# A residual block of two quantized 3x3 convolutions: shared products one chunk ahead, shared sums made at the result's place, and 69 nested chunks in place of 61

## The chip, the cores and the metric

The kernel runs on the 8 cores of one Trainium2 chip. Each core has TensorE (PE, matrix products into PSUM, with PEld, its weight loads), VectorE (DVE), ScalarE (ACT), GpSimd (POOL) and SyncE (SP, which here issues most DMA transfers), an on-chip memory (SBUF) of 128 partitions, and 16 DMA engines. The metric is the device time of the slowest core in microseconds; a kernel's time is the median of its runs.

## The reference

```python
def _quant_ste(x, bits):                 # symmetric, one scale per tensor
    n = float(2 ** (bits - 1) - 1)
    s = jnp.max(jnp.abs(x)) + 1e-12
    xq = jnp.round(x / s * n) / n * s
...
identity = x                             # (32, 128, 56, 56)
out = _qconv(x, w1)                      # quantize both, 3x3 convolution, padding 1
out = _bn(out, gamma1, beta1)            # mean and variance over batch, rows, columns
out = jax.nn.relu(out)
out = _qconv(out, w2)
out = _bn(out, gamma2, beta2)
out = out + identity
return jax.nn.relu(out)
```

Each stage needs a number of the whole tensor before the next can begin: the range of x, then mean, variance and top of the first convolution's result, then mean and variance of the second's.

## The kernel before

Every core does the first convolution in full for all 32 images (it needs the statistics of all 128 channels), and the second for its own 16 output channels. Channels lie on the 128 partitions. `ring` holds 16 slots of one image each (3136 floats per partition); the first 15 hold images, the last one, slot SLOTS, is scratch during the first convolution and takes an image after it.

1. Range of x (0 to 163 us). SP loads all 32 images, VectorE finds the range (L700), TensorE waits.
2. First convolution (165 to 469 us). 128 chunks: image p of 32, chunk c of 4, g = 4p + c. A chunk is 7 pairs of output rows, 28 x 2 columns. The products are made with fewer multiplications than direct: pairs of rows share a product, and, in a nested chunk, pairs of columns too. `shared` products are those that several outputs need, `own` products those of one output each.
   - ACT rounds image p + 1 into `q` (`quantize`, L584, two halves). VectorE adds pairs of its rows into `u` (`add_half`, L755), GpSimd adds pairs of its columns into `v12` (`add_cols`, L390) and, for nested chunks, into `v12_odd` (`add_cols_odd`, L398, two buffers). A half of `u` or `v12` is overwritten only after both shared products of the image before have read it (`half_free`).
   - TensorE makes the shared products of chunk g (L466 to L507) into `shared_psum` (two buffers, g % 2): 3 matmuls of 392 columns from `u` and 2 of 196 from `v12`, in nested chunks 2 more of 196 from `v12_odd`. Then the own products (L508 to L525) into `own_psum` (two buffers), which waits for `combined` of chunk g - 2: 8 matmuls of 196 and 6 of 392 in a plain chunk, 16 of 196 in a nested one.
   - ACT copies the shared products to `shared` in scratch slot SLOTS (L607, two buffers). GpSimd adds them up (L409): one row of sums in a plain chunk (392 elements), two in a nested one (784). VectorE adds own products and shared sums into the result in the image's ring slot (`combine`, L779), and counts a finished chunk's statistics (`count`, L786, twice 392 elements); `aggregate` (L800) once per image.
   - SP stores the first 17 images to `y_spill` (`y1_d`) and loads the next images into the freed slots.
   - NESTED lists the nested chunks: c = 0 and c = 2 of images 1 to 31, without (31, 2): 61 of 128.
   - ACT measures chunks 0 and 1 of the last image (`measure`, L594) for VectorE's sake.
3. Second convolution (476 to 565 us), over r = 0 to 31. r = 0 to 14 are the images still in ring slots; r = 15 is loaded back into slot SLOTS, in pieces, as scratch comes free; r = 16 to 31 are loaded back into slots as these are read (L359 to L369). ACT (L629) and VectorE (L881) rescale and round, TensorE multiplies (L551). In the same queue, behind, SP loads `x_own`, the core's part of x for the residual.
4. Statistics of the second result, then scale, add, ReLU (VectorE L911, ACT L638) and the store of `out` (SP L379).

What slot SLOTS holds in stage 2 is laid out by `small`: `shared` 2 x 6 x 196 = 2352 floats, `v12` 420, `v12_odd` 224 (KEPT is the end of these, 2996), then `sets` with the statistics (137, to 3133). PE, ACT, POOL and DVE each have one program of their own, written out by hand, in order; all waits are semaphores.

## Time and profile before

| | |
|---|---|
| Median of 3 runs | 596.8 us (596.0 to 596.84) |
| Profiled execution | 594.81 us |
| its span on the slowest core (core 2) | 593.0 us (cores: 589.3 to 593.0) |
| TensorE busy in the span | 396.9 us (67%), 4314 matmuls |
| VectorE | 509.9 us (86%) |
| ScalarE | 269.6 us (45%) |
| GpSimd | 286.5 us (48%) |
| DMA | 148.33 MB, mean 250 GB/s |

A profile shows one execution on its slowest core. An engine's busy time is the sum of its instructions' times; an instruction that waits inside, for something that no semaphore shows, counts as busy.

### The profile page before, as it was taken

The numbers are of one execution on the slowest core, as the hardware profiler recorded it, in microseconds if no ns is written. First come the engines' busy times: TensorE is split into PE (matmuls) and PEld (weight loads), VectorE is DVE, ScalarE is ACT, GpSimd is POOL, SyncE is SP. The second block draws the span as 40 slices with busy tenths as digits, with TensorE's granted clock in tenths as the row PEclk, the third lists the DMA queues.
The fourth block names the chain that finished last, engine by engine and source line by source line (L and its number), as shares of the span: only waits on it lengthen the run. The fifth ranks groups of instructions, "written<-read, shape, count | busy, mean of one in ns | idle before, by whom it ended". The sixth has DMA issues, their size and how long they took to land.

```text
span 593.0 us, 10756 instructions; the slowest of 8 cores (589.3 to 593.0 us)
## 1 busy us (share of the span) xinstructions
PE 396.9 (67%) x4314; PEld 303.2 (51%) x4314; DVE 509.9 (86%) x836; ACT 269.6 (45%) x254; POOL 286.5 (48%) x268
## 2 busy tenths in 40 slices
PE   0000000000699999999999999999999997887610
PEld 0000000000367877888787778878777675565400
DVE  1189998677989999999999999999999986786484
ACT  0000000000056666575666657566665485676455
POOL 4000000000069999999999999999999500000000
PEclk9999999999999999999999999999999999999965
DMA  8999999999705999999999980000000399999988
GB/s 246 333 341 344 343 340 347 342 339 334 250 15 197 279 312 336 315 349 320 348 322 333 327 281 2 1 2 1 1 2 2 75 317 338 338 341 341 337 323 292
DMA packets 18481, 148.33 MB, mean 250 GB/s; under 512 B 2176, under 2 KB 3712, under 8 KB 8064
## 3 DMA queue, kind: packets, MB, share of 16 engines
q1 hardware_dynamic: 17568, 146.26, 73.8%
q10 hardware_dynamic: 864, 1.39, 0.9%
q8 instruction: 34, 0.56, 0.4%
q14 instruction: 15, 0.12, 0.1%
HBM read 113.92 MB, written 33.72 MB: 249 GB/s over the span
## 4 chain that ended last, share of the span: by engine, by line
DVE 53%; DMA 22%; issue 12%; PE 8%; ACT 3%; SPq 0%; POOL 0%; ACTq 0%; DVEq 0%
DVE ring L786 17%; DVE ring L779 15%; DMA ring<-x 11%; DVE ring L700 9%; DMA ring<-y_spill 7%; PE psum L551 6%; DVE u L755 6%; DMA ring<-gamma_rows 4%; ACT ring L638 2%; DVE by_image L800 1%; PE psum L450 1%; ACT q L629 1%; DVE by_image L779 1%; DVE taps_and_x L911 1%; DVE q L766 0%
## 5 line engine op out<-in xcount | busy, mean ns | idle before, releaser
L409 POOL TENSOR_TENSOR ring<-ring 128x392 f32<-128x392 f32 (+1 forms) x128 | 188.2, 1471 | 24.4 <-ACT ring L607 15.7
L584 ACT ACTIVATE q<-ring,numbers 128x1680 uint16<-128x1680 f32 (+1 forms) x62 | 105.5, 1702 | 119.4 <-DVE numbers L743 119.4
L517 PE MATMUL psum<-q,taps_and_x 128*128 128x196 f16 x1512 | 153.6, 249 | 0.1
L607 ACT COPY ring<-psum 128x588 f32<-128x588 f32 (+1 forms) x128 | 92.7, 724 | 111.3 <-PE psum L505 66.8
L390 POOL TENSOR_TENSOR ring<-q 128x420 f16<-128x420 f16 (+1 forms) x65 | 59.8, 920 | 159.5 <-DVE q L766 159.5
L517 PEld LDWEIGHTS psum<-q,taps_and_x 128*128 128x128 f16 x1512 | 132.9, 96 | 0.3 <-DVE by_image L779 0.3
L786 DVE BATCH_NORM_STATS2 ring<-ring 128x6 f32<-128x392 f32 x252 | 129.2, 551 | 0.1
L779 DVE CUSTOM_DVE_ANT_0 ring<-psum,ring 128x784 f32<-128x784 f32 x128 | 122.4, 956 | 2.0 <-POOL ring L409 1.9
L700 DVE TENSOR_REDUCE ring<-ring 128x1 f32<-128x3136 f32 x29 | 97.8, 3414 | 14.5 <-DMA ring<-x 14.5
L450 PE MATMUL psum<-w_t 128*128 128x384 f16 x92 | 18.9, 349 | 110.2 <-DVE ring L737 109.6
L470 PE MATMUL psum<-u,taps_and_x 128*128 128x392 f16 x256 | 86.2, 337 | 0.2 <-DVE u L755 0.2
L551 PE MATMUL psum<-q,w_t 128*32 128x392 f16 x1536 | 72.5, 342 | 16.5 <-issue 13.1
L470 PE MATMUL psum<-q,taps_and_x 128*128 128x392 f16 x268 | 79.7, 338 | 0.0
L629 ACT ACTIVATE q<-ring,numbers 128x1568 uint16<-128x1568 f32 x32 | 57.9, 1813 | 33.0 <-PE psum L551 23.9
L551 PEld LDWEIGHTS psum<-q,w_t 128*32 128x32 f16 x1536 | 52.7, 96 | 36.3 <-issue 24.1
L450 PEld LDWEIGHTS psum<-w_t 128*128 128x128 f16 x92 | 8.6, 103 | 119.9 <-issue 110.5
L755 DVE TENSOR_TENSOR u<-q 128x812 f16<-128x812 f16 (+1 forms) x65 | 63.7, 980 | 0.1
L881 DVE TENSOR_SCALAR q<-ring,numbers 128x1568 uint16<-128x1568 f32 x32 | 35.1, 1100 | 25.1 <-PE psum L551 17.0
L468 PE MATMUL psum<-q,taps_and_x 128*128 128x392 f16 x134 | 45.3, 338 | 0.0
L468 PE MATMUL psum<-u,taps_and_x 128*128 128x392 f16 x128 | 43.1, 337 | 0.0
L499 PE MATMUL psum<-ring,taps_and_x 128*128 128x196 f16 x256 | 42.2, 246 | 0.0
L499 PEld LDWEIGHTS psum<-ring,taps_and_x 128*128 128x128 f16 x256 | 24.5, 96 | 21.5
(104 smaller groups left out, 284.2 us busy)
## 6 DMA issues: line engine op xcount, KB each, us to landing
ring<-x SPq DMA_DIRECT2D x46, 1568.0 KB, 35.8
y_spill<-ring SPq DMA_DIRECT2D x17, 1568.0 KB, 15.0
ring<-y_spill SPq DMA_DIRECT2D x15, 1568.0 KB, 26.2
ring<-x SPq DMA_DIRECT2D x12, 392.0 KB, 25.7
ring<-x_own SPq DMA_DIRECT2D x3, 1568.0 KB, 41.0
out<-ring SPq DMA_DIRECT2D x12, 392.0 KB, 4.8
ring<-y_spill SPq DMA_DIRECT2D x2, 784.0 KB, 9.0
ring<-w ACTq DMA_DIRECT2D x2, 576.0 KB, 20.8
```

What stands on the lines that cost most here:

```text
L409: nc.gpsimd.tensor_tensor(here[:, 0:2 * rows].rearrange("p (r k) n -> p r k n", k=2), here[:, 2:4].rearrange("p (r k) n -> p r k n", r=1). ...
L468: return pe.matmul(out, weights, crossed, start=start, stop=stop)
L470: return pe.matmul(out, weights, both, start=start, stop=stop)
L499: mm = pe.matmul(shared_psum[:, g % 2, 2], w1_t[:, 5 * k + 1, :], v12[:, half, at + k:at + k + CP, :], start=(k == 0), stop=(k == 1))
L517: mm = pe.matmul(bank, w1_t[:, ODD_ROW * row + 5 * k + weight, :], rows(c, row + 2 * k)[:, :, AT_COL[at_col]:AT_COL[at_col] + W2], start=( ...
L551: mm = pe.matmul(psum[32 * row:32 * row + 32, r % Y2_BANKS, 0:N2], w2_t[:, ky, dx, :, :].rearrange("p k o -> p (k o)"), q[:, r % 2, first: ...
L584: nc.scalar.activation(pixels(p, lo, hi), pixels_in(p, lo, hi), ACT.Identity, bias=v("raised"), scale=v("x_steps")).then_inc(q_ready, 1)
L607: nc.scalar.copy(shared[:, g % 2, 2:2 + parts], shared_psum[:, g % 2, 0:parts]).then_inc(shared_out, 1)
L700: nc.vector.tensor_reduce(x_max[:, a:a + 1], ring[:, a % SLOTS, :], AX.X, ALU.max, apply_absolute_value=True).then_inc(range_found, 1)
L755: nc.vector.tensor_tensor(u[:, h, lo:hi, :], q[:, p % 2, first + 2 * lo:first + 2 * hi - 1:2, :], q[:, p % 2, first + 1 + 2 * lo:first + 2 ...
L779: nc.vector.tensor_tensor_reduce(y1_chunk(g), own_psum[:, g % 2], shared[:, g % 2, 0:4], 1.0, LOWEST, ALU.add, ALU.max, tops[:, g:g + 1]). ...
L786: op = nc.vector.bn_stats(stats[:, p % 2, 2 * c + e, :], y1_chunk(g)[:, 2 * e:2 * e + 2, :])
```

## The change

Four things, none of which alters what is computed:

- TensorE's order. `make_shared(g)` and `make_own(g)` are now functions, and the order is shared(0), then shared(g + 1), own(g) for each g: before, it was shared(g), own(g). The wait for `first_ready` and `q_ready` moves to the own products. A new semaphore `rows_done` tells when the three matmuls from `u` are done.
- The sums' place. ACT copies the two parts from `u` straight into the result's place in the image's ring slot (`y1_chunk(g)[:, 2:4]`), after `rows_done`; for image 0 this waits until all of it is rounded. A second copy brings the one or two parts from `v12` into a small `cols` (2 x 2 x 196 floats) in slot SLOTS, once GpSimd has summed chunk g - 2. GpSimd sums in place, and `combine` reads and writes the same place.
- Slot SLOTS. Scratch shrinks from 3133 to 1565 floats (UNUSED). SP loads the 1571 floats behind UNUSED of image r = 15 in stage 2, when the last image of x is on its way, and the rest in two pieces at the stage's end.
- Nested chunks. Chunk 1 of images 1, 5, ..., 29 becomes nested: 69 instead of 61. GpSimd's `add_cols_odd` runs for both chunks of a half. VectorE's `add_half` comes after chunks 0 and 2 instead of 1 and 3, and ACT's first two measurements come one chunk later.

```diff
@@ -39,7 +39,7 @@
 CN = CP * W
 CN2 = CP * W2
-NESTED = [(p, c) for p in range(1, B) for c in (0, 2) if (p, c) != (B - 1, 2)]
+NESTED = [(p, c) for p in range(1, B) for c in range(CH) if (c % 2 == 0 or (c == 1 and p % 4 == 1)) and (p, c) != (B - 1, 2)]
 BY_ACT = (0, 1)
 COUNTED = B * CH - len(BY_ACT)
 HALVES = ((0, 30), (30, H))
@@ -149,7 +149,7 @@
-        shared = small(2 * 6 * CN2).rearrange("p (g k n) -> p g k n", g=2, k=6)
+        cols = small(2 * 2 * CN2).rearrange("p (g r n) -> p g r n", g=2, r=2)
         v12 = small(PAIRS // 2 * W2 + W2, F16).rearrange("p (h r b) -> p h r b", h=2, b=W2)
         v12_odd = small((CP + 1) * W2, F16).rearrange("p (f r b) -> p f r b", f=2, b=W2)
@@ -163,6 +163,7 @@
         free = 2 * CH * 2 * 6 + 3
         sums = sets[:, free:free + 2 * len(BY_ACT)]
         squares = sets[:, free + 2 * len(BY_ACT):free + 3 * len(BY_ACT)]
+        UNUSED = used[0]
         early = ring[:, SLOTS - 1, :]
         w_raw = early[:, 0:9 * P].rearrange("p (t o) -> p t o", t=9)
@@ -170,7 +171,7 @@
         g21, g01 = (early[:, (10 + 3 * k) * P:(13 + 3 * k) * P] for k in range(2))
-        w2_raw = ring[:, SLOTS, 6 * CN2:6 * CN2 + 9 * P]
+        w2_raw = ring[:, SLOTS, UNUSED:UNUSED + 9 * P]
         w_own = early[:, 16 * P:16 * P + 9 * OC].rearrange("p (t o) -> p t o", t=9)
         TAPS = 23
@@ -239,6 +240,7 @@
         v12_odd_ready = sem("v12_odd_ready")
         first_ready = sem("first_ready")
         u_ready = sem("u_ready")
+        rows_done = sem("rows_done")
         shared_done = sem("shared_done")
         own_done = sem("own_done")
         shared_out = sem("shared_out")
@@ -299,6 +301,11 @@
             return z_rows(r).bitcast(U16)[:, :, 1:1 + W].rearrange("p (i e) (k b) -> p e k i b", e=2, k=2)[:, e]
+        def y1_chunk(g):
+
+            p, c = divmod(g, CH)
+            return ring[:, slot_b(p), :].rearrange("p (x c n) -> p x c n", x=4, c=CH)[:, :, c, :]
+
         def halves_before(p):
             return 2 * (p - 1), len(FIRST) + 2 * (p - 1)
@@ -342,19 +349,18 @@
                 if p > 0:
                     next_x(p - 1)
             next_x(B - SLOTS - 1)
+            sp.dma_start(ring[:, SLOTS, UNUSED:HW], y1_d[:, place_at(SLOTS), UNUSED:HW]).then_inc(x_loaded[SLOTS], 16)
             sp.dma_start(x_held, x_own[:, TAPS * P // 2:(XE - 1) * N2]).then_inc(early_loaded, 16)
             sp.wait_ge(shared_done, B * CH)
             sp.dma_start(ident, diagonal).then_inc(ident_loaded, 16)
             sp.dma_start(same_place, same_channel).then_inc(par_loaded[2], 16)
             sp.dma_start(x_last, x_own[:, (XE - 1) * N2:XE * N2]).then_inc(early_loaded, 16)
-            sp.wait_ge(combined, B * CH - 1)
-            sp.dma_start(ring[:, SLOTS, 0:6 * CN2], y1_d[:, place_at(SLOTS), 0:6 * CN2]).then_inc(x_loaded[SLOTS], 16)
             sp.wait_ge(own_done, B * CH)
             sp.dma_start(x_early, x_own[:, 0:TAPS * P // 2]).then_inc(early_loaded, 16)
             sp.wait_ge(combined, B * CH)
-            sp.dma_start(ring[:, SLOTS, 6 * CN2:KEPT], y1_d[:, place_at(SLOTS), 6 * CN2:KEPT]).then_inc(x_loaded[SLOTS], 16)
+            sp.dma_start(ring[:, SLOTS, 0:KEPT], y1_d[:, place_at(SLOTS), 0:KEPT]).then_inc(x_loaded[SLOTS], 16)
             sp.wait_ge(aggregated, B)
-            sp.dma_start(ring[:, SLOTS, KEPT:HW], y1_d[:, place_at(SLOTS), KEPT:HW]).then_inc(x_loaded[SLOTS], 16)
+            sp.dma_start(ring[:, SLOTS, KEPT:UNUSED], y1_d[:, place_at(SLOTS), KEPT:UNUSED]).then_inc(x_loaded[SLOTS], 16)
             for r in range(SLOTS + 1, B):
                 j = SLOT_C[r]
@@ -404,19 +410,20 @@
             for g in range(B * CH):
                 p, c = divmod(g, CH)
                 pool.wait_ge(shared_out, g + 1)
-                here = shared[:, g % 2]
+                here = y1_chunk(g)
                 rows = 2 if (p, c) in NESTED else 1
                 nc.gpsimd.tensor_tensor(here[:, 0:2 * rows].rearrange("p (r k) n -> p r k n", k=2),
                                         here[:, 2:4].rearrange("p (r k) n -> p r k n", r=1).broadcast_to([P, rows, 2, CN2]),
-                                        here[:, 4:4 + rows].rearrange("p (r k) n -> p r k n", k=1).broadcast_to([P, rows, 2, CN2]),
+                                        cols[:, g % 2, 0:rows].rearrange("p (r k) n -> p r k n", k=1).broadcast_to([P, rows, 2, CN2]),
                                         ALU.add).then_inc(summed, 1)
                 if c % 2 == 1 and p + 1 < B:
                     h = c // 2
                     pool.wait_ge(q_ready, halves_before(p + 1)[0] + h + 1)
                     pool.wait_ge(shared_done, half_free(p + 1, h))
                     add_cols(p + 1, h, 0, PAIRS // 2 + 1)
-                    if (p + 1, c - 1) in NESTED:
-                        add_cols_odd(p + 1, c - 1)
+                    for near in (c - 1, c):
+                        if (p + 1, near) in NESTED:
+                            add_cols_odd(p + 1, near)
             pool.wait_ge(measured, len(BY_ACT))
             for k in range(len(BY_ACT)):
                 own_set = last_sets[:, 3 * k:3 * k + 3]
@@ -460,69 +467,79 @@
             pe.wait_ge(first_ready, 1)
             stay_warm(1)
...
+            def taps_of(out, weights, lines, kx, start, stop):
+
+                if kx == 1:
+                    crossed = lines[:, :, 0:2 * HELD].rearrange("p i (k b) -> p k i b", k=2)[:, ::-1, :, 0:W2]
+                    return pe.matmul(out, weights, crossed, start=start, stop=stop)
+                both = lines[:, :, kx // 2:kx // 2 + W].rearrange("p i (k b) -> p k i b", k=2)
+                return pe.matmul(out, weights, both, start=start, stop=stop)
+
+            def make_shared(g):
+
+                p, c = divmod(g, CH)
+                half, at = c // 2, (c % 2) * CP
+                if p == 0 and c < len(FIRST):
+                    pe.wait_ge(u_ready, c + 1)
+                elif p > 0 and c % 2 == 0:
+                    pe.wait_ge(u_ready, halves_before(p)[1] + half + 1)
+                if g >= 2:
+                    pe.wait_ge(shared_out, g - 1)
+                for kx in range(3):
+                    mm = taps_of(shared_psum[:, g % 2, 0:2], w1_t[:, SHARED_ROW + kx, :],
+                                 u[:, half, at:at + CP, :], kx, kx == 0, kx == 2)
+                mm.then_inc(rows_done, 1)
+                if p == 0 and c < len(FIRST):
+                    pe.wait_ge(v12_ready, c + 1)
+                elif p > 0 and c % 2 == 0:
+                    pe.wait_ge(v12_ready, halves_before(p)[1] + half + 1)
+                for k in range(2):
+                    mm = pe.matmul(shared_psum[:, g % 2, 2], w1_t[:, 5 * k + 1, :],
+                                   v12[:, half, at + k:at + k + CP, :], start=(k == 0), stop=(k == 1))
+                if (p, c) in NESTED:
+                    f = NESTED.index((p, c))
+                    pe.wait_ge(v12_odd_ready, f + 1)
+                    for k in range(2):
+                        mm = pe.matmul(shared_psum[:, g % 2, 3], w1_t[:, ODD_ROW + 5 * k + 1, :],
+                                       v12_odd[:, f % 2, k:k + CP, :], start=(k == 0), stop=(k == 1))
+                mm.then_inc(shared_done, 1)
+
+            def make_own(g):
+
+                p, c = divmod(g, CH)
+
+                def rows(d):
                     first = 2 * c * CP + d
                     return q[:, p % 2, first:first + 2 * CP - 1:2, :]
...
+                if p == 0 and c < len(FIRST):
+                    pe.wait_ge(first_ready, c + 1)
+                elif p > 0 and c < 2:
+                    pe.wait_ge(q_ready, halves_before(p)[0] + c + 1)
+                if g >= 2:
+                    pe.wait_ge(combined, g - 1)
+                for row in range(2):
+                    if row == 0 or (p, c) in NESTED:
+                        for col in range(2):
+                            bank = own_psum[:, g % 2, 2 * row + 1 - col]
+
+                            for n, (weight, at_col) in enumerate((((0, 0), (3, 2)), ((4, 1), (2, 3)))[col]):
+                                for k in range(2):
+                                    mm = pe.matmul(bank, w1_t[:, ODD_ROW * row + 5 * k + weight, :],
+                                                   rows(row + 2 * k)[:, :, AT_COL[at_col]:AT_COL[at_col] + W2],
+                                                   start=(n == 0 and k == 0), stop=(n == 1 and k == 1))
+                    else:
                         for k in range(2):
...
+                            for kx in range(3):
+                                mm = taps_of(own_psum[:, g % 2, 2:4], w1_t[:, ODD_ROW + 5 * k + kx, :],
+                                             rows(1 + 2 * k), kx, k == 0 and kx == 0, k == 1 and kx == 2)
+                mm.then_inc(own_done, 1)
+
+            make_shared(0)
+            for g in range(B * CH):
+                if g + 1 < B * CH:
+                    make_shared(g + 1)
+                make_own(g)
             pe.wait_ge(shared_out, B * CH)
             stay_warm(6)
@@ -600,20 +617,24 @@
             for p in range(B):
                 for c in range(CH):
                     g = p * CH + c
+                    act.wait_ge(rows_done, g + 1)
+                    if p == 0:
+                        act.wait_ge(first_ready, len(FIRST))
+                    nc.scalar.copy(y1_chunk(g)[:, 2:4], shared_psum[:, g % 2, 0:2])
                     act.wait_ge(shared_done, g + 1)
                     if g >= 2:
-                        act.wait_ge(combined, g - 1)
-                    parts = 4 if (p, c) in NESTED else 3
-                    nc.scalar.copy(shared[:, g % 2, 2:2 + parts], shared_psum[:, g % 2, 0:parts]).then_inc(shared_out, 1)
+                        act.wait_ge(summed, g - 1)
+                    rows = 2 if (p, c) in NESTED else 1
+                    nc.scalar.copy(cols[:, g % 2, 0:rows], shared_psum[:, g % 2, 2:2 + rows]).then_inc(shared_out, 1)
                     if p == 0 and c == 0:
                         quantize(1, 1)
                     elif p > 0 and c < 2 and p + 1 < B:
                         quantize(p + 1, c)
-                    elif p == B - 1 and c == 1:
+                    elif p == B - 1 and c == 2:
                         act.wait_ge(own_done, (B - 1) * CH)
                         act.wait_ge(pivot_ready, 1)
                         measure(0, 0)
-                    elif p == B - 1 and c == 2:
+                    elif p == B - 1 and c == 3:
                         measure(1, 0)
             measure(0, 1).then_inc(measured, 1)
             measure(1, 1).then_inc(measured, 1)
@@ -768,15 +789,10 @@
                 dve.wait_ge(first_ready, k + 1)
                 add_rows(0, *FIRST_PAIRS[k])
-            def y1_chunk(g):
-
-                p, c = divmod(g, CH)
-                return ring[:, slot_b(p), :].rearrange("p (x c n) -> p x c n", x=4, c=CH)[:, :, c, :]
-
             def combine(g):
                 dve.wait_ge(own_done, g + 1)
                 dve.wait_ge(summed, g + 1)
-                nc.vector.tensor_tensor_reduce(y1_chunk(g), own_psum[:, g % 2], shared[:, g % 2, 0:4],
+                nc.vector.tensor_tensor_reduce(y1_chunk(g), own_psum[:, g % 2], y1_chunk(g),
                                                1.0, LOWEST, ALU.add, ALU.max, tops[:, g:g + 1]).then_inc(combined, 1)
             def count(g):
@@ -831,7 +847,7 @@
                     aggregate(p - 1)
                     if p == B - 1:
                         aggregate_others()
-                if c % 2 == 1 and p + 1 < B:
+                if c % 2 == 0 and p + 1 < B:
                     add_half(p + 1, c // 2)
                 if c == 0 and UNITS <= p < UNITS + 4:
```

## Rows read from the trace of the kernel before

**Rows 1.** The page's chain, by engine; then busy time by engine, clock, DMA share, GB/s

```profile
DVE 53%; DMA 22%; issue 12%; PE 8%; ACT 3%; SPq 0%; POOL 0%; ACTq 0%; DVEq 0%
...
165.00:468.60 303.60, 303.37 (x2678) 240.28 (x2678) 301.40 (x612) 190.73 (x197) 277.81 (x254) 1.00 0.56 183
```

**Rows 2.** Timeline, PE, chunks 57 to 59: start us, us, engine, line

```profile
300.44 0.33 PE L470 MATMUL psum<-u,taps_and_x 128*128 128x392 f16 x1
...
302.90 0.33 PE L470 MATMUL psum<-u,taps_and_x 128*128 128x392 f16 x1
...
303.76 1.57 PE L517 MATMUL psum<-q,taps_and_x 128*128 128x196 f16 x16
305.17 0.33 PE L470 MATMUL psum<-u,taps_and_x 128*128 128x392 f16 x1
```

**Rows 3.** Timeline, POOL and DVE, the same stretch

```profile
300.12 1.86 POOL L409 TENSOR_TENSOR ring<-ring 128x784 f32<-128x784 f32 x1
...
301.28 1.14 DVE L755 TENSOR_TENSOR u<-q 128x812 f16<-128x812 f16 x1
...
302.34 0.96 DVE L779 CUSTOM_DVE_ANT_0 ring<-psum,ring 128x784 f32<-128x784 f32 x1
302.35 1.03 POOL L409 TENSOR_TENSOR ring<-ring 128x392 f32<-128x392 f32 x1 [0.36 <-ACT ring L607]
...
303.32 0.93 POOL L390 TENSOR_TENSOR ring<-q 128x420 f16<-128x420 f16 x1
...
304.85 3.16 POOL L409 TENSOR_TENSOR ring<-ring 128x784 f32<-128x784 f32 x2
...
306.28 0.85 DVE L755 TENSOR_TENSOR u<-q 128x812 f16<-128x812 f16 x1
```

**Rows 4.** Groups by line and shape, POOL: busy us, mean ns, idle before

```profile
L390 POOL TENSOR_TENSOR ring<-q 128x420 f16<-128x420 f16 x63 | 58.4, 926 | 0.9 <-DVE q L766 0.9
...
L398 POOL TENSOR_TENSOR ring<-q 128x224 f16<-128x224 f16 x61 | 35.3, 578 | 0.0
```

**Rows 5.** The same view, ACT

```profile
L607 ACT COPY ring<-psum 128x784 f32<-128x784 f32 x61 | 49.6, 813 | 66.8 <-PE psum L505 66.8
...
L607 ACT COPY ring<-psum 128x588 f32<-128x588 f32 x67 | 43.1, 644 | 44.5 <-PE psum L499 42.6 <-DVE by_image L779 1.9
```

**Rows 6.** Timeline, the first convolution's start

```profile
165.90 0.86 PE L517 MATMUL psum<-q,taps_and_x 128*128 128x196 f16 x8
165.96 0.37 DVE L755 TENSOR_TENSOR u<-q 128x406 f16<-128x406 f16 x1
...
167.53 0.58 DVE L755 TENSOR_TENSOR u<-q 128x812 f16<-128x812 f16 x1
167.57 1.32 POOL L390 TENSOR_TENSOR ring<-q 128x420 f16<-128x420 f16 x1 [0.86 <-DVE q L766]
...
171.05 0.63 PEld L517 LDWEIGHTS psum<-q,taps_and_x 128*128 128x128 f16 x8 [0.30 <-DVE by_image L779]
```

**Rows 7.** Timeline, its end: the last own product and the last combine

```profile
468.34 0.34 PE L470 MATMUL psum<-q,taps_and_x 128*128 128x392 f16 x1
...
468.92 0.96 DVE L779 CUSTOM_DVE_ANT_0 ring<-psum,ring 128x784 f32<-128x784 f32 x1
```

**Rows 8.** Busy time by window; SP's timeline; the chain; DMA issues, us to landing

```profile
466.90:475.80 8.90, 8.19 (x51) 4.35 (x49) 8.02 (x26) 3.88 (x8) 3.23 (x9) 1.00 0.77 167
475.80:561.00 85.20, 70.54 (x1491) 51.20 (x1488) 59.16 (x86) 55.05 (x32) 0.00 (x0) 1.00 1.00 336
...
466.94 0.33 SPq L347 DMA_DIRECT2D u<-diagonal  x1
...
475.79 0.32 SPq L363 DMA_DIRECT2D ring<-y_spill  x1
...
520.45 40.47 DMA ring<-y_spill
...
ring<-y_spill SPq DMA_DIRECT2D x1, 70.0 KB, 10.4
```

More of the change, by code:

```diff
@@ L461, in _ @@
             stay_warm(1)
-            for p in range(B):
-                def taps_of(out, weights, lines, kx, start, stop):
-                    if kx == 1:
-                        crossed = lines[:, :, 0:2 * HELD].rearrange("p i (k b) -> p k i b", k=2)[:, ::-1, :, 0:W2]
-                        return pe.matmul(out, weights, crossed, start=start, stop=stop)
-                    both = lines[:, :, kx // 2:kx // 2 + W].rearrange("p i (k b) -> p k i b", k=2)
-                    return pe.matmul(out, weights, both, start=start, stop=stop)
-                def rows(c, d):
+            def taps_of(out, weights, lines, kx, start, stop):
[4 more added lines that the diff above has]
+                return pe.matmul(out, weights, both, start=start, stop=stop)
```

47 lines of the change are left out of this document (removed).

## The prediction

> **What bounds the kernel now.** I read the chain that ended last, then the busy time of a whole-stage window, then one image as a timeline. All numbers are of the profiled execution: span 593.0 us, its own time 594.81 us, which lies 2.0 us under the median of 596.8 us; each change below is a difference, taken off that median. The chain [rows 1] names VectorE for 53% of the span, and in the stage of the first convolution (165.0 to 468.6 us) VectorE, TensorE and GpSimd all look full [rows 1]: 301.4, 303.4 and 277.8 us of 303.6. Only one can be the bound. The timeline of chunks 57 to 59 [rows 2] settles it. TensorE begins its shared products at 300.44, 302.90 and 305.17: a plain chunk takes 2.46 us, a nested one 2.27, with no hole between matmuls. 67 x 2.46 + 61 x 2.27 = 303.3 us, and the stage took just that. So TensorE sets the pace from its first matmul to its last.
>
> VectorE only seems full. Its L755 (sum of two rows, u) takes 0.58 us when GpSimd lets it [rows 6], but 1.14 and 0.85 us here [rows 3], and both times it ends 0.43 to 0.44 us after a GpSimd L409 does (one from 300.12 for 1.86, to 301.98; the first of the pair from 304.85, by the same 1.86, to 306.71). From 301.28 to 301.98 and from 306.28 to 306.71 it waits, 1.13 us per image, and the profile counts that as busy. An image takes two plain and two nested chunks, 9.46 us, of which VectorE needs 8.33. The Trainium skill, SBUF — State Buffer, "Who interferes with whom", says that a VectorE instruction with two SBUF inputs and a GpSimd one that reads SBUF lock each other out for a whole instruction; the trace agrees (0.44 us behind the other's end).
>
> The last stages are set by something else. From 475.8 to 561 us the DMA engines are 100% busy at 336 GB/s while TensorE is busy for 70.5 of 85.2 us, and the reload issued at 520.45 lands 40.5 us later; r = 31, the output and all behind it wait for that [rows 8]. What is taken out of this queue comes off the end.
>
> **The change part by part.**
>
> Shared products one chunk ahead. It removes no TensorE work, and TensorE has no hole to fill, so by itself it is worth 0 inside the stage. It gives slack: sums are made from products that come one chunk (2.3 to 2.5 us) earlier against their own product. Today own(58) begins at 303.76, and combine(56), which it needs, ends at 303.30 [rows 2, 3]: 0.46 us spare.
>
> At the start it costs. S(1) now stands before O(0) and waits for VectorE's second u (L755 from 165.96 for 0.37), while S(0) is through at 165.90: a hole of about 0.45 us, where O(0) runs today [rows 6]. GpSimd's v12 of chunk 1, begun beside that u, is asked for 0.5 us after S(1) begins. Against it, today's hole of about 0.25 us at O(2) (171.05, waiting for the first combine) [rows 6] goes. ACT's first copy must now wait for all of image 0 to be rounded (167.5, where the last u begins), but GpSimd is not free to sum before 168.89 anyway [rows 6]. Net +0.25 us.
>
> At the end the last combine waits for the last product alone. Today it starts at 468.92, 0.24 us after TensorE's last own product ends (468.34 + 0.34) and behind GpSimd's last sum too [rows 7]. I take -0.15 us. ACT's two measurements are made one chunk later in its order, but shared products are one earlier, so they don't move.
>
> Sums at the result's place. One copy of 784 or 588 elements becomes two (392, then 392 or 196). From 813 and 644 ns [rows 5] one element costs 0.86 ns and the fixed part is 0.14 us, so 128 x 0.14 = 18 us more of ACT, busy for 190.7 of 303.6 us today [rows 1]; each second copy waits only for the sum of two chunks before, no longer for the combine. I take 0. What it would cost without this cover is at most 0.14 us per chunk on the way to GpSimd. Combine and L409 keep their elements, with a step of 784 floats between parts. No row shows that form: today's L409 with two rows takes 1.86 us for 784 elements, 2.37 ns each, the plain one 1.03 us for 392, 2.63 ns each [rows 3]. I bound the new form by this spread, -0.10 to +0.10 us for 392 elements, and take 0; 0.04 us of it enters a rival.
>
> add_half after even chunks. VectorE reaches it one chunk earlier; the rounding that it needs (ACT's, for the next image's half) is done by then, since ACT does it right after the copy of chunk 0 or 1 and copies a chunk ahead. Behind it on VectorE stand the combines. Its two waits on GpSimd per image stay, of 0 to 1.86 us each, with 1.1 us of slack per image to hold them.
>
> Eight more nested chunks. TensorE: 8 x (2.46 - 2.27) = -1.5 us. GpSimd: an L409 of 784 in place of 392 elements and one more L398, in images 1, 5, ..., 29. This is the tight place, so I count GpSimd from one start to the next [rows 3]: a plain L409 0.97 us (302.35 to 303.32, 0.06 less than it takes), a two-row L409, an L390 and an L398 their 1.86, 0.93 and 0.58 less 0.05, that is 1.81, 0.88 and 0.53 [rows 3, 4]. An image is 2 x (1.81 + 0.97 + 0.88 + 0.53) = 8.38 us; four images, one of them with three nested chunks, 33.5 + 0.84 + 0.53 = 34.9 us. TensorE needs 4 x 9.46 - 0.19 = 37.65. But L755 now meets GpSimd twice an image in back-to-back work; today the first meeting falls into GpSimd's pause (301.98 to 302.35). A meeting lengthens GpSimd by at most 0.27 us where the next L409 came just behind (pair from 304.85: 3.16 - 1.86 = 1.30 against 1.03) and by 0.40 where L755 began first (L390 at 167.57: 1.32 against 0.93 [rows 4, 6]). With 8 meetings in four images GpSimd needs 37.1 to 38.1 us; I take 0.30, 37.3 us, 99% of TensorE's. The three-nested image puts it 1.4 us behind, which the earlier products can hold (0.46 + 2.3 us of slack), and then it hardly catches up. So some stalls must come: I take 0.1 us per such image, 0.8 us in all, and -0.7 us is left of the nesting. Bounds: -1.5 us, and at 0.40 per meeting 8 x (38.1 - 37.65) - 1.5 = +2.1 us.
>
> Reload of image 15's slot. Of the 3136 floats per partition of scratch slot SLOTS, three loads bring all today, when the stage ends. Now 1571 come early, inside the stage, in which the DMA engines are busy for 0.56 of the time [rows 1], so 1571 x 512 B = 0.80 MB leaves the busy queue. And ident, same_place and x_last (0.34 MB), issued from 466.94 after the last shared product, come about 3 us earlier. Today the queue gets 2.70 MB (3136 + 1472 of x_early + 672 floats, x 512 B) before the first load of r = 16 at 475.79. From 466.9 to 475.8 it moved 167 GB/s x 8.9 = 1.49 MB [rows 8], so 1.2 MB was left over. With 1.56 MB to move after the last product, and 1.3 to 1.4 MB moved by then, about 0.2 MB is left. That is 1.0 MB less, 3.1 us at 0.33 MB/us; since a new load needs over a microsecond to flow, the engines may idle for 0.6 us. Bounds: 0.80 MB less a 1 us idle, -1.4 us; 3.7 us if all is cleared. I take -2.5 us. The loads of x_own queue behind the same stream and shift with it, and so does the output.
>
> Sum: +0.25 - 0.15 - 0.7 - 2.5 = -3.1 us: 591.7 for the profiled execution, **593.7 us** for the median.
>
> **The rivals.**
>
> GpSimd becomes the bound (slower). It decides from 37.65 us for four images, 0.34 us per meeting; the kernel is slower once that stage loses the 2.4 us that the rest gives, so from about 38.1 us, 0.40 us per meeting. At 0.40, and with L409 3% longer at its strided place (16 x 0.04 = 0.6 us), four images take 38.7: 8 x 1.05 - 1.5 = +6.9 us in the stage, so 596.8 + 6.9 - 2.4 = 601.3 us. For it: GpSimd's 277.8 of 303.6 us today, and the 0.40 once seen. Against: its pauses, into which meetings can fall. Were GpSimd held off for L755's whole 0.58 us, four images would take 34.9 + 8 x 0.58 = 39.5 us: +13.3 - 2.4 us, 607.7 us (chance 0.02; the rows show 0.27 to 0.40). The Trainium skill's rule above, a lock for the whole instruction, would have it so.
>
> The stalls eat the nesting and the queue gives half. Stage +0.4 in sum, queue -1.4 us: 595.8 us. For it: the spare 0.46 us of today is small, and u for the next image and the combine of chunk 3 both lie behind L755.
>
> The queue gives nothing, since its engines idle until r = 16 comes. Then only -0.6 us: 596.2 us. For it: the 167 GB/s before 475.8, far under 336. Against: the last small load needs 10 us to land, so there was a backlog [rows 8].
>
> All goes well: no stalls, queue -3.5 us: 596.8 - 4.9 = 591.9 us.
>
> **How the numbers follow.** Forecast (592.4 to 595.0) 0.45; all well (under 592.4) 0.12; stalls with half of the queue, or nothing of the queue, 595.0 to 597.0, 0.27; GpSimd the bound 0.16 (0.02 of it at the full hold), from 597 up. The range for 8 in 10 is 591.5 to 598.5. About 0.2% (1.2 us) can be told from no change: faster than 595.6 has 0.45 + 0.12 and 0.10 of the third, 0.67; within 0.2%, the rest of the third and 0.01, 0.18; slower 0.15.
>
> **What would show it.** Right: S(1) right behind S(0) with a hole of 0.4 us; plain chunks still 2.46 and nested 2.27 us; the last own product about 0.5 us earlier; GpSimd over 96% busy; the last reload landing some 3 us earlier. Wrong: holes in TensorE before own products in images 1, 5, ..., 29, with GpSimd's L409 as what VectorE's combine waits for; L755 lengthening L409 by over 0.4 us; DMA share well under 1 at 470 to 480 us; or a stage that does not get shorter.

## The result, and the profile after

The changed kernel takes 598.95 us as a median of 5 runs, the kernel before 596.8 us: the ratio is 1.004, with a 95% interval of 1.0028 to 1.0052. It is slower by some 0.4%, where 593.7 us and a range of 591.5 to 598.5 us had been forecast. In one of the five, at 615.8 us, the cores of one die ran at a lower granted clock (0.93 to 0.95 in place of 0.98), and the ratio leaves it out. The profiled execution took 598.95 us, its span 597.2 us on core 4.

First the busy time and the shares of the chain from the page, then the stage of the first convolution as a window (columns as in [rows 1]; there 303.37, 301.40 and 277.81 us of PE, DVE and POOL).

```profile
PE 398.5 (67%) x4346; PEld 302.9 (51%) x4346; DVE 508.1 (85%) x836; ACT 280.2 (47%) x382; POOL 306.1 (51%) x276
...
PE 27%; POOL 27%; DMA 17%; DVE 14%; issue 10%; ACT 2%; SPq 1%; another core or an unknown queue 1%; ACTq 0%; DVEq 0%
```

The window of the stage:

```profile
168.50:475.20 306.70, 303.12 (x2708) 241.70 (x2709) 299.42 (x610) 201.38 (x325) 297.45 (x262) 1.00 0.56 184
```

GpSimd has gone from 277.8 to 297.5 us busy, and now stands in the chain with 27%, where it had 0%. The spans of single cores differ by when their input arrives (the first convolution begins at 165.0 to 169.0 us), so I measure stages: from the first shared product's start to the last own matmul's start the first convolution took 303.1 us on all eight cores before, and takes 306.5 to 306.7 us now. **That is +3.5 us.** From there to the start of the second convolution it is 8.2 us before, 8.4 after; the second convolution itself takes 86.5 us as a mean of the cores before and 85.9 after, and what follows 28.2 and 27.6 us. So +3.5 + 0.2 - 0.6 - 0.6 = +2.5 us, beside 2.15 us between the medians. The last two are small beside what they vary by: over the kernels of this document that load every reload in full they are 84.3 to 86.8 and 27.4 to 29.0 us.

Where the 3.5 us are, the timeline shows. At image 6 (chunks 25 to 27; start us, us, engine, line):

```profile
232.39 0.85 DVE L776 TENSOR_TENSOR u<-q 128x812 f16<-128x812 f16 x1
...
232.75 3.16 POOL L415 TENSOR_TENSOR ring<-ring 128x784 f32<-128x784 f32 x2
233.16 1.79 DVE L771 TENSOR_TENSOR numbers<-numbers 128x1 f32<-128x1 f32 x1
...
234.88 0.96 DVE L795 CUSTOM_DVE_ANT_1 ring<-psum,ring 128x784 f32<-128x784 f32 x1
...
235.90 0.79 PE L528 MATMUL psum<-q,taps_and_x 128*128 128x196 f16 x7 [1.29 <-DVE by_image L795]
```

L771 multiplies one number per partition by itself, for the scale of the first normalization. It takes 1.79 us, from the moment after GpSimd has begun a two-row sum to that sum's end, and the combine behind it (L795) and the own products behind that wait. One image later its neighbour L772 meets the next sums in the same way, now for 0.97 us. TensorE there loses 0.57 us for a u and 0.90 us for the combine behind L772. That u stands ahead of L772: in the order that L771 has upset it waits for a whole two-row sum and takes 1.83 us itself.

```profile
243.18 1.83 DVE L776 TENSOR_TENSOR u<-q 128x812 f16<-128x812 f16 x1
...
245.07 0.34 PE L476 MATMUL psum<-u,taps_and_x 128*128 128x392 f16 x1 [0.40 <-DVE u L776]
...
246.85 0.88 PE L528 MATMUL psum<-q,taps_and_x 128*128 128x196 f16 x8 [0.75 <-DVE by_image L795]
```

At the stage's start, and at its end, where image 31's u (L776) meets a two-row sum that no L404 now precedes:

```profile
168.50 0.34 PE L476 MATMUL psum<-u,taps_and_x 128*128 128x392 f16 x1
...
169.77 0.34 PE L476 MATMUL psum<-u,taps_and_x 128*128 128x392 f16 x1 [0.40 <-DVE u L776]
...
466.06 3.16 POOL L415 TENSOR_TENSOR ring<-ring 128x784 f32<-128x784 f32 x2
...
466.35 1.99 DVE L776 TENSOR_TENSOR u<-q 128x812 f16<-128x812 f16 x1
468.40 0.34 PE L476 MATMUL psum<-u,taps_and_x 128*128 128x392 f16 x1 [0.63 <-DVE u L776]
```

The last combine begins 0.75 us after the start of the last own matmul (475.17), where it was 0.58 us before [rows 7]: VectorE still counts the chunk before.

```profile
474.97 1.04 DVE L802 BATCH_NORM_STATS2 ring<-ring 128x6 f32<-128x392 f32 x2
475.93 0.96 DVE L795 CUSTOM_DVE_ANT_1 ring<-psum,ring 128x784 f32<-128x784 f32 x1
```

Measured from start to start, less a matmul's usual pitch, TensorE's holes are 0.55 us at the start (0.23 us before, at the first combine), 1.45 + 0.57 + 0.90 = 2.9 us at images 6 and 7, and 0.80 + 0.27 = 1.1 us at the end. With -1.5 us for eight nested chunks these make 2.8 of the 3.5 us. The remaining 0.7 us are waits of 0.05 to 0.15 us: four images now take from 340.03 to 377.80, 37.77 us, against the 37.63 us of four times 9.455 less 0.19.

```profile
340.03 0.33 PE L476 MATMUL psum<-u,taps_and_x 128*128 128x392 f16 x1
...
377.80 0.33 PE L476 MATMUL psum<-u,taps_and_x 128*128 128x392 f16 x1
```

As windows (PE, PEld, DVE, ACT, POOL), a stretch of the kernel before and then these four images: GpSimd, the fifth number, had 2.6 us to spare in four images and now has none.

```profile
300.00:337.60 37.60, 37.60 (x336) 29.93 (x335) 37.60 (x77) 23.80 (x25) 35.01 (x32) 1.00 0.99 329
...
340.03:377.80 37.77, 37.77 (x343) 30.34 (x342) 37.15 (x77) 25.38 (x40) 37.77 (x34) 1.00 0.52 178
```

GpSimd's groups of after, by line and shape, beside [rows 4] and the L409 rows of [rows 3]:

```profile
L415 POOL TENSOR_TENSOR ring<-ring 128x784 f32<-128x784 f32 x69 | 142.3, 2067 | 0.0
L415 POOL TENSOR_TENSOR ring<-ring 128x392 f32<-128x392 f32 x59 | 60.7, 1030 | 6.6 <-ACT ring L628 6.6
L396 POOL TENSOR_TENSOR ring<-q 128x420 f16<-128x420 f16 x63 | 58.6, 931 | 0.9 <-DVE q L787 0.9
L404 POOL TENSOR_TENSOR ring<-q 128x224 f16<-128x224 f16 x69 | 44.3, 646 | 0.0
```

Alone, each instruction takes what it took: the sum at its new, strided place costs nothing (1.03 us for 392 elements; 1.85 us for the shortest of 784). But 43 of the 69 two-row sums take 2.2 us, and 14 of the 69 L404 0.92 us: 0.35 us more, each time because a u of VectorE came in ahead. That is the price of a meeting, twice an image.

### The profile page after: what moved, and what is told of

Same layout as the page of the kernel before. It is cut to its first block, busy times and chain, and to the rows that moved or that the text cites. A ratio compares the mean times of both kernels' runs of the same rounds, so it can differ in the third digit from the quotient of the medians.

```text
span 597.2 us, 10990 instructions; the slowest of 8 cores (592.6 to 597.2 us)
## 1 busy us (share of the span) xinstructions
PE 398.5 (67%) x4346; PEld 302.9 (51%) x4346; DVE 508.1 (85%) x836; ACT 280.2 (47%) x382; POOL 306.1 (51%) x276
## 4 chain that ended last, share of the span: by engine, by line
PE 27%; POOL 27%; DMA 17%; DVE 14%; issue 10%; ACT 2%; SPq 1%; another core or an unknown queue 1%; ACTq 0%; DVEq 0%
POOL ring L415 16%; PE psum L568 12%; DMA ring<-x 12%; DVE ring L721 6%; POOL ring L396 6%; PE psum L528 6%; DMA ring<-gamma_rows 4%; POOL ring L404 4%; PE psum L476 4%; PE psum L474 2%; ACT ring L659 2%; PE psum L457 2%; DVE ring L802 2%; DVE ring L795 1%; SPq L338 1%
## 5 line engine op out<-in xcount | busy, mean ns | idle before, releaser
L415 POOL TENSOR_TENSOR ring<-ring 128x784 f32<-128x784 f32 (+1 forms) x128 | 201.0, 1589 | 6.6 <-ACT ring L628 6.6
L528 PE MATMUL psum<-q,taps_and_x 128*128 128x196 f16 x1576 | 159.3, 249 | 2.2 <-DVE by_image L795 2.0
L528 PEld LDWEIGHTS psum<-q,taps_and_x 128*128 128x128 f16 x1576 | 138.2, 96 | 3.8 <-DVE by_image L795 2.5
L795 DVE CUSTOM_DVE_ANT_1 ring<-psum,ring 128x784 f32<-128x784 f32 x128 | 122.7, 958 | 7.1 <-POOL ring L415 6.6
L623 ACT COPY ring<-psum 128x392 f32<-128x392 f32 x128 | 61.4, 480 | 65.6 <-PE psum L476 63.9
L568 PE MATMUL psum<-q,w_t 128*32 128x392 f16 x1536 | 74.0, 347 | 13.8 <-issue 13.8
L476 PE MATMUL psum<-q,taps_and_x 128*128 128x392 f16 x236 | 70.2, 338 | 0.0
L568 PEld LDWEIGHTS psum<-q,w_t 128*32 128x32 f16 x1536 | 50.9, 97 | 36.9 <-issue 21.5
L776 DVE TENSOR_TENSOR u<-q 128x812 f16<-128x812 f16 (+1 forms) x65 | 56.7, 872 | 0.1
L628 ACT COPY ring<-psum 128x392 f32<-128x392 f32 (+1 forms) x128 | 53.3, 416 | 7.3 <-POOL ring L415 7.0
L404 POOL TENSOR_TENSOR ring<-q 128x224 f16<-128x224 f16 x69 | 44.3, 646 | 0.0
```

What stands on the lines that cost most here:

```text
L404: nc.gpsimd.tensor_tensor(v12_odd[:, f % 2], rows[:, :, 0:W2], rows[:, :, HELD:HELD + W2], ALU.add).then_inc(v12_odd_ready, 1)
L415: nc.gpsimd.tensor_tensor(here[:, 0:2 * rows].rearrange("p (r k) n -> p r k n", k=2), here[:, 2:4].rearrange("p (r k) n -> p r k n", r=1). ...
L476: return pe.matmul(out, weights, both, start=start, stop=stop)
L528: mm = pe.matmul(bank, w1_t[:, ODD_ROW * row + 5 * k + weight, :], rows(row + 2 * k)[:, :, AT_COL[at_col]:AT_COL[at_col] + W2], start=(n = ...
L568: mm = pe.matmul(psum[32 * row:32 * row + 32, r % Y2_BANKS, 0:N2], w2_t[:, ky, dx, :, :].rearrange("p k o -> p (k o)"), q[:, r % 2, first: ...
L623: nc.scalar.copy(y1_chunk(g)[:, 2:4], shared_psum[:, g % 2, 0:2])
```

## The experiments

Each group of kernels had its own runs of the kernel before on the same chip (medians 594.2 to 596.6 us), so ratios are compared. "Stage" is the first convolution as measured above; it agrees between cores within 0.3 us, and is the finer measure.

| kernel | ratio to before (95%) | stage, us |
|---|---|---|
| the change | 1.004 (1.0028 to 1.0052) | 306.6 |
| scalar_form | 1.0006 (0.9997 to 1.0016) | 303.8 |
| nested_61 | 1.0002 (0.9994 to 1.0011) | 303.7 |
| nested_76 | 1.019 (1.0161 to 1.0219) | 313.3 |
| before_69 | 1.009 (1.0076 to 1.0103) | 308.2 |
| before_scalar | 0.9993 (0.9983 to 1.0003) | 303.1 |
| order_back | 0.9997 (0.9987 to 1.0006) | 303.4 |
| half_odd | one run, 645.1 us | 352.7 |
| late_load | 1.0048 (1.0035 to 1.0061) | 306.6 |
| half_reload | one run, 588.6 us | 306.6 |
| best_67 | 0.9974 (0.9964 to 0.9985) | 302.5 |

**scalar_form**

```diff
-lambda: nc.vector.tensor_tensor(v("unit2"), v("unit"), v("unit"), ALU.mult),
-lambda: nc.vector.tensor_tensor(v("unit_gamma"), v("unit"), gamma, ALU.mult))
+lambda: nc.vector.tensor_scalar(v("unit2"), v("unit"), v("unit"), None, ALU.mult),
+lambda: nc.vector.tensor_scalar(v("unit_gamma"), v("unit"), gamma, None, ALU.mult))
```

> The changed kernel with one edit: the two one-element VectorE products of unit_steps (L771, L772: unit x unit, unit x gamma), tensor_tensor with two SBUF inputs, are written as tensor_scalar with the second factor as a scalar pointer. Same numbers. Theory A (the lock on the port shared with GpSimd): in the changed kernel these two took 1.79 and 0.97 us at 233.2 and 244.9 us instead of 0.14, ending with a GpSimd sum, and TensorE then waited 1.45, 0.57 and 0.90 us for combines and u. As tensor_scalar they take under 0.25 us, these three holes go, the stage is 2.5 to 2.9 us shorter, and the time is 596.1 to 596.5 us against 598.95. Theory B (GpSimd is simply full, and the two are where its lag shows): the holes appear elsewhere, and the time stays within 0.6 us of 598.95.

The stage falls by 2.8 us to 303.8, as expected, and the ratio from 1.004 to 1.0006, some 2.0 us, where 2.5 to 2.9 were expected of it. In its timeline the same product behind the same u takes 0.20 us, and the combine follows at once:

```profile
229.93 0.85 DVE L776 TENSOR_TENSOR u<-q 128x812 f16<-128x812 f16 x1
230.70 0.20 DVE L771 TENSOR_SCALAR numbers<-numbers 128x1 f32<-128x1 f32 x1
230.83 0.96 DVE L795 CUSTOM_DVE_ANT_1 ring<-psum,ring 128x784 f32<-128x784 f32 x1
```

All three holes at images 6 and 7 are gone. Theory A holds: two instructions on one number per partition cost 2.8 us. The holes of 0.8 and 0.27 us at the end stay.

**before_scalar** (the same edit to the kernel before)

> The kernel before with one edit: the two one-element products of unit_steps as tensor_scalar. In its trace they take 0.13 to 0.16 us and meet no GpSimd sum. Expected: the first convolution stays at 303.1 us and the time within 0.1% of the kernel before. Were the form itself worth the 2.8 us that it gave in scalar_form, the stage would fall to 300.3 us.

303.1 us, as expected. The form is worth nothing where it meets no sum.

**nested_61**

```diff
-... for c in range(CH) if (c % 2 == 0 or (c == 1 and p % 4 == 1)) ...
+... for c in range(CH) if c % 2 == 0 ...
```

> The changed kernel with the old NESTED list, 61 chunks; all else of the change stays. Theory A (the two one-element products, and the end, cost the time; nesting is nearly free): those instructions still meet GpSimd's sums, TensorE has 1.5 us more to do, so 598 to 600 us. Theory B (the eight nested chunks fill GpSimd): GpSimd has 1.4 us of slack more per four images, the sums come early, the holes at 236 to 247 us shrink below 1 us in all, and the time is 595.5 to 597 us.

Theory B's number: 303.7 us, no hole over 0.15 us between the start (0.56) and the end (0.18). L771 and L772 still meet GpSimd, but for 0.53 us each:

```profile
229.82 0.53 DVE L771 TENSOR_TENSOR numbers<-numbers 128x1 f32<-128x1 f32 x1
```

So both theories were half of it. The waiting product is the mechanism; that it falls behind the start of a 1.85 us sum, and that there is no slack left to take it, comes of the eight chunks. Against scalar_form (303.8 us) it also gives the eight chunks' own worth: nothing. TensorE's 1.5 us are given back, 0.9 us at the end and the rest in the small waits. At the end the u of image 31 waits for a two-row sum here too (it takes 2.11 us), and TensorE loses 0.18 us by it; in the change it loses 1.1 us, since VectorE and GpSimd come to this meeting with no slack.

**nested_76**

```diff
-(c == 1 and p % 4 == 1)
+(c == 1 and p % 2 == 1 and p < B - 1)
```

> The changed kernel with chunk 1 nested in all odd images up to 29, 76 chunks in place of 69. Theory B (GpSimd, full at about 37.8 us per four images, sets the pace from here): two images, one with three nested chunks, need 2 x 9.08 + 1.37 = 19.5 us of GpSimd against 18.7 of TensorE, so the stage gains some 9 us, about 608 us, with VectorE's combine waiting for GpSimd. If GpSimd still had room, TensorE would have 7 x 0.19 = 1.3 us less to do: 597.6 us.

313.3 us, +6.7 us (1.019 against 1.004, 9 us, in the timed runs; the profiled execution has one core at 606.2 us and the next at 601.3). GpSimd is busy throughout (window; PE, PEld, DVE, ACT, POOL), and two images take 19.55 us, as the count of 2 x 9.08 + 1.37 = 19.5 had it (9.08 us is the prediction's 8.38 us per image with two meetings of 0.35 us, 1.37 us the price of a third nested chunk, 0.84 + 0.53):

```profile
300.00:339.00 39.00, 38.53 (x346) 30.02 (x344) 37.84 (x76) 25.63 (x41) 39.00 (x35) 1.00 1.01 333
```

The count of GpSimd's time is right, and 69 chunks, one in four images, lie just at its edge: 4 x 9.08 + 1.37 = 37.7 us, where 37.77 were measured and TensorE wants 37.63.

**before_69** (the old order and place; 69 nested chunks)

```diff
-NESTED = [... for c in (0, 2) if (p, c) != (B - 1, 2)]
+NESTED = [... for c in range(CH) if (c % 2 == 0 or (c == 1 and p % 4 == 1)) ...]
...
-if (p + 1, c - 1) in NESTED:
-    add_cols_odd(p + 1, c - 1)
+for near in (c - 1, c):
+    if (p + 1, near) in NESTED:
+        add_cols_odd(p + 1, near)
```

> The kernel before with one edit: 69 nested chunks (and the second add_cols_odd that this needs), the old order of shared and own products, the old place of the sums. It tells what the nested chunks cost without the chunk of lead. If the lead is what carries a GpSimd that is 1.4 us behind in images 1, 5, ..., 29: the old order has 0.46 us to spare, so TensorE waits some 1 us in each of these images, also because add_cols_odd of the next image waits for a shared product that stands behind an own product, and the time is 603 to 607 us. If the lead is worth nothing: 596.8 - 1.5 = 595.3 us.

308.2 us, 5.1 us over the kernel before. The ratio of 1.009 makes 602.2 us beside 596.8, just under the 603 to 607 us that were expected. The hole is 0.69 us where 1 us was expected, once in each image with three nested chunks (0.45 us in the last), where u is late. One more of 0.68 us stands at image 7.

```profile
184.77 0.34 PE L471 MATMUL psum<-q,taps_and_x 128*128 128x392 f16 x1
185.63 0.33 PE L471 MATMUL psum<-u,taps_and_x 128*128 128x392 f16 x1 [0.52 <-issue]
```

The chunk of lead, with the earlier add_half that it needs, is what carries the eight chunks: 303.8 us with it (scalar_form), 308.2 without. These two kernels differ in the sums' place and in the form of the two products as well. With 61 chunks neither is worth more than 0.3 us (order_back, before_scalar); with 69 they were not tried alone.

**order_back** (61 nested chunks; shared(g), own(g))

```diff
-make_shared(0)
 for g in range(B * CH):
-    if g + 1 < B * CH:
-        make_shared(g + 1)
+    make_shared(g)
     make_own(g)
```

> The changed kernel with the old order of products, shared(g) then own(g), and 61 nested chunks: so the sums' new place, the two copies, add_half after even chunks and the early load alone. If the lead is worth nothing when GpSimd has room (TensorE had no hole before): the first convolution takes 303.1 us as before, against 303.7 in nested_61, where the lead costs 0.56 us at the start. If the new place of the sums or add_half's new position needs the lead: more than 304 us, with TensorE waiting for combines.

303.4 us. With 61 chunks the lead is worth nothing inside the stage, and costs 0.3 us at its start (303.7). The new place of the sums and of add_half cost at most 0.3 us.

**half_odd** (61 nested chunks; add_half after chunks 1 and 3)

```diff
-if c % 2 == 0 and p + 1 < B:
+if c % 2 == 1 and p + 1 < B:
     add_half(p + 1, c // 2)
```

> The changed kernel with 61 nested chunks and one edit: add_half after chunks 1 and 3 again, as before, with the lead kept. Shared(p + 1, 0) is then asked for right after own(p, 2), but its u is made only after combine(p, 1) and a count. If TensorE waits for it: some 0.5 to 1.5 us per image, the first convolution 320 to 345 us. If there is room: 303.7 us as in nested_61.

352.7 us, 49 us more than nested_61, over the upper end of what was expected. All waits of the stage, by who waited for whom (us in total, times, longest):

```profile
PEld psum L476 <- DVE u L776: 54.3, 64, 1.1
PE psum L476 <- DVE u L776: 38.7, 63, 0.9
```

Twice an image the shared products ask for a u that VectorE has yet to make. Moving add_half forward is part of the lead, not an edit of its own.

**late_load**

```diff
-sp.dma_start(ring[:, SLOTS, UNUSED:HW], y1_d[...])      # in the middle of the stage
...
+sp.wait_ge(combined, B * CH - 1)
+sp.dma_start(ring[:, SLOTS, UNUSED:HW], y1_d[...])
 sp.wait_ge(own_done, B * CH)
```

> The changed kernel with one edit: the 1571 floats of slot SLOTS behind UNUSED are loaded at the end of the first convolution (once all but one chunk are combined, where the kernel before began its first piece) instead of in the middle. If the DMA queue sets the second convolution's end and had a backlog, as predicted: 0.80 MB more stand in it, the last reload lands 1.4 to 2.5 us later after the last own product, and the time is 1 to 2.5 us above the changed kernel's (0.2 to 0.4%). If the engines would have idled anyway: no difference, 0.1% at most. The first convolution keeps its 306.6 us.

1.0048 against 1.004, 0.5 us, and the intervals overlap: by them the early load is worth anything from nothing to 1.5 us. As a mean of the cores, the last reload lands 90.0 us after the last own matmul, against 90.1 us with the early load and 90.6 us in the kernel before. So the 0.80 MB out of the queue are not the most of -2.5 us that the forecast had. That they are worth nothing isn't shown. From the last own matmul's start to the span's end, as a mean of the cores, the four kernels that load late take 122.6 to 123.0 us, and six of the seven others with full reloads 121.4 to 122.1 us (order_back 123.2), some 1 us less.

**half_reload** (only half of each of the images r = 16 to 31 is loaded back)

```diff
-sp.dma_start(ring[:, j, :], y1_d[:, place_at(r), :])
+sp.dma_start(ring[:, j, 0:HW // 2], y1_d[:, place_at(r), 0:HW // 2])
```

> The changed kernel with one part of the computation left out: of the images r = 16 to 31 only half is loaded back (1568 of 3136 floats per partition, the rest of the slot keeps an older image), so the output is not the reference's. It tells what sets the end of the second convolution. If the DMA stream does (the prediction's view): the last reload lands some 40 us earlier and the second convolution, 85.9 us as a mean of the cores in the changed kernel, falls to 70 us or less, TensorE's own work of 32 x 2.13 us. If TensorE with its stops of 1.4 to 2.8 us (issue) does: it keeps 82 to 86 us, as long as the stops stay. In between: the stops come from the full DMA queue too, and go with it.

In between, as the third case had it. The second convolution falls from 85.9 to 75.8 us as a mean of the cores, not to 70. In TensorE's starts the steps over 0.6 us sum to 15.1 us per core before this edit and 5.6 after; the rest, 70.8 and 70.2 us, is nearly all its own work. First the waits of the changed kernel, then those of this one:

```profile
PEld psum L568 <- issue: 21.5, 27, 2.8
PE psum L568 <- issue: 13.8, 11, 2.4
```

```profile
PEld psum L568 <- issue: 12.7, 27, 2.4
PE psum L568 <- issue: 5.7, 7, 2.1
```

So TensorE's stops ("issue", waiting for nothing that the profile shows) shrink with the load of the DMA engines. That instructions are fetched through these engines would explain it (the page lists 34 transfers of an "instruction" kind); it wasn't tried. What bounds this stage is TensorE's 70 us plus stops that are fewer with half the reloads; the 15 us between 70.8 and 85.9 are not a queue's length from which bytes can be taken one for one.

**best_67**

```diff
-(c == 1 and p % 4 == 1)
+(c == 1 and p % 5 == 1 and p < B - 1)
...
-    if g + 1 < B * CH:
+    if g == 0:
+        make_own(0)
+    if g + 1 < B * CH:
         make_shared(g + 1)
-    make_own(g)
+    if g > 0:
+        make_own(g)
```

together with scalar_form's edit.

> The changed kernel with three edits: chunk 1 nested in images 1, 6, 11, ..., 26 alone (67 nested chunks), the two one-element products as tensor_scalar, and own(0) ahead of shared(1) at the start. If GpSimd's time per cycle is the count: five images need 5 x 9.08 + 1.37 = 46.8 us of GpSimd against 47.1 of TensorE, so each of the six extra chunks gives its 0.19 us in full (-1.1), the hole of 0.56 us at the start shrinks to some 0.25, and the stage takes 302.2 to 302.6 us (before: 303.1; scalar_form: 303.8); with the shorter reload the time is 0.2 to 0.4% under the kernel before. If the extra chunks cost time whatever their spacing, the stage stays at 303.5 us or more and the time within 0.1% of the kernel before.

302.5 us, 0.6 us under the kernel before, and 0.9974 (0.9964 to 0.9985) of its time, some 1.5 us faster. Of the 1.1 us against nested_61, about 0.4 is the start (its hole of 0.56 became 0.15), the rest, 0.7 of the 1.1 us that six nested chunks take from TensorE, is their net worth at this spacing.

## Why the prediction was wrong, point by point

The forecast was -3.1 us and the profiles show +2.5, a miss of 5.6 us: 2.9 us are the two one-element products that no term held, 1.4 the end, 1.3 the reload. The other terms are within 0.1 us.

**That TensorE sets the pace of the first convolution, and VectorE only seems full: right.** Every hole of TensorE that was made or closed moved the stage by as much, and an image without waits keeps its 9.45 us, or 9.27 with a third nested chunk. In the change this holds until GpSimd is full: from about 340 us on four images follow GpSimd's 37.77 us, 0.14 us over TensorE's.

**The start, +0.25 us: right.** The hole is 0.55 us, the old one of 0.23 us went: +0.3 us. **The end, -0.15 us: wrong in sign.** The last combine begins 0.17 us later behind the last own product, not sooner, since it stands behind VectorE's count. And the step did not look two chunks ahead of it: TensorE waits 1.1 us there, since u of image 31 meets a two-row sum with no slack left. Where (31, 2) is not nested, the L404 that usually takes that meeting is missing.

**Sums at the result's place, 0: right**, within 0.3 us (order_back). **add_half after even chunks, 0: right**; it is a condition of the lead (half_odd, +49 us).

**Eight more nested chunks, -0.7 us: about right for the small waits, wrong for all that came with them.** The small waits are 0.7 us where 0.8 was taken, so -1.5 + 0.7 = -0.8 us. The price per meeting was too low: 0.30 taken, 0.35 measured, and the prediction itself says that GpSimd decides from 0.34. GpSimd's need in four images is so 37.7 us and not 37.3. That the waits came out at 0.7 us all the same is in part luck, as they were taken by feel and not worked out from this price. With the end's 0.9 us the chunks gave nothing (nested_61 against scalar_form). The spare time, "0.46 + 2.3 us of slack", was enough for the chunk that GpSimd was behind, but not for anything else that came on top.

**What the forecast left out: 2.9 us, the largest part of the miss.** It used the lock between two engines for L755 alone, "Its two waits on GpSimd per image stay", and put any other VectorE instruction's wait at nothing. The two products L771 and L772 (in `unit_steps`) have two SBUF inputs as well. In the trace of before they took 0.14 us and stood in no row; in an engine that meets GpSimd at every step, they waited for a sum's end. The Trainium skill, SBUF — State Buffer, "Who interferes with whom", states that a VectorE instruction with two SBUF inputs contends with a GpSimd one that reads SBUF, and that one with at most one, outside the 2-port modes, does not. The traces agree on both: the product took 1.79 us as tensor_tensor and 0.20 us as tensor_scalar, whose second factor is a scalar pointer. The forecast cited this rule and did not go through the code for other instructions that it covers.

**The reload, -2.5 us: wrong in size.** From the start of the second convolution on, the profiles are 1.2 us shorter (-0.6 - 0.6), and by late_load the early load is worth some 0.5 to 1 us, not clear of noise. The backlog did vanish as counted: the last piece landed 4.6 us after the first load of r = 16 was issued before the change, and lands 0.3 us after it now (means of the cores). But that load's first half then takes 5.2 us to land (7.3 us before), of which 0.8 MB at 0.33 MB/us is 2.4 us. The step had allowed 0.6 us in which the DMA engines idle. They stood still for 0 to 2.9 us per core, 1.5 us as a mean, before this load's data flowed, and never for 0.3 us in the kernel before. Two windows of the change on core 4, where it was issued at 482.81 (last columns: DMA share, GB/s), and one of the kernel before on core 2, after its issue at 475.79:

```profile
482.00:483.00 1.00, 1.00 (x8) 0.49 (x5) 1.00 (x2) 1.00 (x1) 0.00 (x0) 1.00 0.00 0
483.00:484.00 1.00, 0.58 (x14) 0.34 (x16) 0.79 (x1) 1.00 (x2) 0.00 (x0) 1.00 0.00 0
...
476.00:477.00 1.00, 0.59 (x13) 0.37 (x16) 0.77 (x1) 1.00 (x2) 0.00 (x0) 1.00 0.90 274
```

From this load's issue to the last landing it is 82.5 us now, 83.1 before. And half_reload shows that the stage follows TensorE's 70 us and its stops. "What is taken out of this queue comes off the end" was read from one wait of 40 us at the end of the chain; in the changed kernel the chain has none of it, runs through TensorE's matmuls, and ends at nearly the same distance.

**The rivals.** "GpSimd becomes the bound" was the nearest in sign and kind, with 601.3 us: its mechanism is there, at 0.35 us a meeting and at a price of 0.7 us. "The queue gives nothing" was nearer than the forecast, with some 1 us in place of 2.5, and the first half of "the stalls eat the nesting" had the direction. All three together, with the 2.9 us that none of them held, give +0.3 + 2.9 + 1.1 + 0.7 - 1.5 in the stage.

## What to carry to other kernels

When an engine is brought from 93% busy (GpSimd's 35.01 of 37.60 us) to all but full, list every instruction of any size that can wait for it, not those alone that wait today: slack that hid them is gone, and a one-element instruction can cost as much as a sum. Such small products are safer as tensor_scalar with a scalar pointer where GpSimd works beside VectorE. Before giving work to an engine near its limit, count its time per cycle from start to start with every meeting, and space the extra work so that each cycle closes (every fifth image here, not every fourth). And a long last wait for a DMA does not make a stage DMA bound: halve the stream once and see.

## What the runs showed of the hardware that was not expected

- A VectorE tensor_tensor on 128x1, 0.14 us alone, took 1.79 us, to the end of a GpSimd sum that had begun before it, on every core (1.79 to 1.80). GpSimd's next instruction took 0.35 us longer behind a u of 0.58 us; why not the whole 0.58 us no run shows.
- TensorE's unexplained stops in the second convolution go from 15.1 to 5.6 us when the stream of reloads is halved.
- 0.8 MB on an all but empty queue land after 5.2 us (r = 16's first half), on a queue with a backlog of 4.6 us after 7.3 us, 2.7 us behind the backlog. By these, an estimate, some 2 us of a transfer's start are hidden when there is a backlog.
